# Attention: the order of scores and value products, and where the row maxima are negated

### Which function is being tuned?

```python
Q = split_heads(x @ Wq + bq)
K = split_heads(x @ Wk + bk)
V = split_heads(x @ Wv + bv)
scores = jnp.einsum('bhqd,bhkd->bhqk', Q, K) * scale
# mask: 0 where |i - j| <= 64 or i == 0 or j == 0, else -inf
scores = scores + longformer_mask(S)[None, None]
attn = jax.nn.softmax(scores, axis=-1)
out = jnp.einsum('bhqk,bhkd->bhqd', attn, V)
```

### What does the change do?

TensorE's order in a step changes in two places: the value products stand behind the first and the fifth exponent product and the two scores that follow, where they stood behind the second and the sixth exponent product. The two operations that negate the maxima become three on GpSimd, between its selects for the third and the fourth key tile. VectorE transposes the negated maxima of a step behind the second maximum of the next step. ScalarE copies the output of the step before behind the seventh exponential, where that stood behind the eighth.

```diff
--- before.py
+++ after.py
@@ -419,6 +419,7 @@
         mx = sb("mx", [P, 2, HQ, NT])
         nm = sb("nm", [P, 2, HQ * NT], F32R)
         mt = sb("mt", [P, 2, 32])
+        rest = sb("rest", [P, HQ * NT])
         junk = sb("junk_s", [P, RING, S], BF16)
         pt = [sb(f"pt{i}", [P, 2, HQ, S if i == 0 else 2 * SIDE]) for i in range(NT)]
         on = sb("on", [P, 2, S])
@@ -433,6 +434,7 @@
         sc_s = sem("a_sc")
         mx_s = sem("a_mx")
         neg_s = sem("a_neg")
+        rest_s = sem("a_rest")
         mt_s = sem("a_mt")
         st_s = sem("a_st")
         exp_s = sem("a_exp")
@@ -478,6 +480,18 @@
                                                   fill=0.0, base=sign * (n % 2) * WIN, channel_multiplier=-sign)
                     last.then_inc(sel_s, 1)
 
+                def negated(u):
+
+                    pool.wait_ge(mx_s, (u + 1) * SG)
+                    if u >= 1:
+                        pool.wait_ge(mt_s, u)
+                    m = mx[:, u % 2].rearrange("p h j -> p (h j)")
+                    pool.tensor_scalar(nm[:, 0], m, -1.0, None, ALU.mult).then_inc(neg_s, 1)
+                    pool.wait_ge(neg_s, 2 * u + 1)
+                    pool.tensor_tensor(rest[:], m, nm[:, 0].bitcast(F32), ALU.add).then_inc(rest_s, 1)
+                    pool.wait_ge(rest_s, u + 1)
+                    pool.tensor_scalar(nm[:, 1], rest[:], -1.0, None, ALU.mult).then_inc(neg_s, 1)
+
                 def take_v(u):
                     b, t = u // UB, u % UB
                     if u >= 2:
@@ -488,10 +502,15 @@
 
                 pool.memset(vx[:], 1.0).then_inc(ones_s, 1)
                 pool.wait_ge(ones_s, 1)
+                negated(0)
+                negated(1)
                 for u in range(NU):
                     take_v(u)
-                    for i in range(1, NT):
-                        near_only(u, i)
+                    near_only(u, 1)
+                    near_only(u, 2)
+                    if u + 2 < NU:
+                        negated(u + 2)
+                    near_only(u, 3)
 
             @block.sync
             def _(sp):
@@ -552,12 +571,11 @@
                         n, m = (S, mask[:, 0:S]) if j == 0 else (WZ[j], mask[:, S:S + WZ[j]])
                         dve.tensor_tensor_reduce(junk[:, (u * SG + g) % RING, 0:n], ps_s[:, (u * SG + g) % RING, 0:n], m, 1.0, -3e38, ALU.add, ALU.max,
                                                  mx[:, u % 2, h, j:j + 1]).then_inc(mx_s, 1)
-                    dve.wait_ge(mx_s, (u + 1) * SG)
-                    m = mx[:, u % 2].rearrange("p h j -> p (h j)")
-                    dve.tensor_scalar(nm[:, 0], m, -1.0, None, ALU.mult).then_inc(neg_s, 1)
-                    dve.wait_ge(neg_s, 2 * u + 1)
-                    dve.scalar_tensor_tensor(out=nm[:, 1], in0=m, scalar=-1.0, in1=nm[:, 0].bitcast(F32),
-                                             op0=ALU.mult, op1=ALU.subtract).then_inc(neg_s, 1)
+                        if u >= 1 and g == 1:
+                            turn(u - 1)
+
+                def turn(u):
+
                     dve.wait_ge(neg_s, 2 * u + 2)
                     if u >= 2:
                         dve.wait_ge(m_in[(u - 2) % SL], ((u - 2) // SL + 1) * 16 * MROWS)
@@ -570,6 +588,8 @@
 
                 for u in range(NU):
                     maxima(u)
+                    if u == NU - 1:
+                        turn(u)
                     if u >= 9 and u % UB == 1:
                         reciprocals((u - 9) // UB)
                 reciprocals(B - 2)
@@ -604,7 +624,7 @@
                         elif i == NT - 1:
                             dst, src = dst[:, :, 0:WZ[i]], src[:, :, 0:WZ[i]]
                         act.activation(dst, src, ACT.Exp, scale=SCALE).then_inc(exp_s, 1)
-                        if n == 7 and u >= 1:
+                        if n == 6 and u >= 1:
                             out_rows(u - 1)
                         if n == 5 and u + 1 < NU:
                             far_rows(u + 1)
@@ -627,6 +647,12 @@
                     out = ps_s[:, n % RING]
                     out = out.rearrange("p (k c) -> p k c", c=P) if j == 0 else out[:, 0:WZ[j]]
                     pe.matmul(out, q, k, start=True, stop=True).then_inc(sc_s, 1)
+
+                def scores(u, n):
+
+                    if u < NU:
+                        score(u, 2 * n)
+                        score(u, 2 * n + 1)
 
                 def exponents(u, n):
 
@@ -694,13 +720,14 @@
                         score(u, g)
                 for u in range(NU):
                     for n in range(SJ):
-                        if u + 2 < NU:
-                            score(u + 2, 2 * n)
-                            score(u + 2, 2 * n + 1)
+                        if n not in (1, 5):
+                            scores(u + 2, n)
                         exponents(u, n)
-                        if u >= 1 and n in (1, 5):
-                            times_v(u - 1, n // 2)
-                            times_v(u - 1, n // 2 + 1)
+                        if n in (0, 4):
+                            scores(u + 2, n + 1)
+                            if u >= 1:
+                                times_v(u - 1, n // 2)
+                                times_v(u - 1, n // 2 + 1)
                 for i in range(NT):
                     times_v(NU - 1, i)
```

### Where does the old version spend its time?

How to read it: one execution, slowest core, us unless ns; L and a number is a source line. 1 busy time by engine, 2 the same in 40 slices (tenths; PEclk the granted TensorE clock), 3 DMA queues, 4 the chain that set the end, 5 groups by cost and what they waited for, 6 DMA issues and landing times. The chain is left out here.

```text
span 1311.0 us, 23503 instructions
## 1 busy us (share of the span) xinstructions
PE 1176.8 (90%) x8906; PEld 969.1 (74%) x8906; DVE 866.9 (66%) x2246; ACT 607.0 (46%) x959; POOL 608.6 (46%) x698
## 2 busy tenths in 40 slices
PE   0997799999999627999997799999999999999997
PEld 0885566666666426988886588888888888888886
DVE  7895577777777146856887766667676667666641
ACT  1340466666666524443221554445555555454442
POOL 8000244444444544522000467666666666665654
PEclk9997799999999967899998799999999999999999
DMA  2589476677675276410031443443444344444311
GB/s 90 196 284 148 118 119 107 111 122 113 112 113 88 69 218 180 126 53 17 33 125 42 155 120 97 122 128 121 129 124 122 101 127 102 124 128 105 105 33 17
DMA packets 62350, 149.09 MB, mean 114 GB/s; under 512 B 14992, under 2 KB 31776, under 8 KB 52896
## 3 DMA queue, kind: packets, MB, share of 16 engines
q1 hardware_dynamic: 49584, 128.72, 38.2%
q0 software_dynamic: 12656, 18.90, 8.1%
HBM read 104.73 MB, written 42.34 MB: 112 GB/s over the span
## 5 line engine op out<-in xcount | busy, mean ns | idle before, releaser
L553 DVE CUSTOM_DVE_ANT_0 junk_s<-ps_s,mask 128x258 bf16<-128x258 f32 (+2 forms) x512 | 210.1, 471 | 91.3 <-PE ps_s L629 91.0
L1779 POOL TENSOR_TENSOR h_lo<-h,h_hi 128x512 fp32r<-128x512 f32 x128 | 177.3, 1398 | 129.5 <-ACT h_hi L1815 129.2
L606 ACT ACTIVATE pt<-ps_p 128x516 f32<-128x516 f32 (+2 forms) x256 | 173.1, 680 | 109.6 <-PE ps_p L650 78.9
L477 POOL TENSOR_SCALAR_AFFINE_SELECT pt<-pt 128x256 f32<-128x256 f32 x352 | 132.2, 415 | 187.1 <-ACT pt L606 187.1
L1889 PE MATMUL ps_gu<-xt_hi,w_hi 128*128 128x512 f32 x512 | 203.8, 398 | 2.1 <-DVE xt_lo L1838 2.1
L1889 PE MATMUL ps_gu<-xt_lo,w_hi 128*128 128x512 f32 x512 | 201.1, 393 | 0.0
L1889 PE MATMUL ps_gu<-xt_hi,w_lo 128*128 128x512 f32 x512 | 200.6, 392 | 0.0
L1854 DVE TENSOR_TENSOR h<-ge,ps_gu 128x512 f32<-128x512 f32 x128 | 87.9, 686 | 169.5 <-ACT ge L1809 156.1
L1716 DVE TENSOR_TENSOR w_lo<-w,w_hi 128x768 fp32r<-128x768 f32 x128 | 173.8, 1362 | 31.3 <-ACT w_hi L1711 27.8
L629 PE MATMUL ps_s<-ks,qs 96*128 96x258 f32 (+2 forms) x512 | 166.9, 372 | 17.6 <-PEq L191 9.0
L1788 POOL DMA_INDIRECT out<-ys,idx x64 | 127.3, 1989 | 72.3 <-ACT ys L1825 57.4
(11 more groups left out here) (220 smaller groups left out, 2412.2 us busy)
## 6 DMA issues: line engine op xcount, KB each, us to landing
w<-in_We SPq DMA_DIRECT2D x48, 1024.0 KB, 4.9
qk_parts<-qk SPq DMA_DIRECT2D x8, 2064.0 KB, 7.8
qs<-qk_parts SPq DMA_DIRECT2D x96, 129.0 KB, 3.9
ks<-qk_parts SPq DMA_DIRECT2D x96, 129.0 KB, 5.6
x<-in_x SPq DMA_DIRECT2D x16, 512.0 KB, 8.1
attn_t<-on SPq DMA_DIRECT2D x32, 256.0 KB, 5.7
ot<-attn_t SPq DMA_DIRECT2D x16, 256.0 KB, 4.5
rd<-rden SPq DMA_DIRECT2D x16, 256.0 KB, 4.1
```

The source lines that it names most:

```text
L477: last = pool.affine_select(out=part, in_=part, pattern=[[0, HQ], [sign, WIN]], compare_op=ALU.is_ge, fill=0.0, base=sign * (n % 2) * WIN, ...
L553: dve.tensor_tensor_reduce(junk[:, (u * SG + g) % RING, 0:n], ps_s[:, (u * SG + g) % RING, 0:n], m, 1.0, -3e38, ALU.add, ALU.max, mx[:, u ...
L606: act.activation(dst, src, ACT.Exp, scale=SCALE).then_inc(exp_s, 1)
L1779: pool.tensor_tensor(h_lo[:, m], h32[:, (e * KI + m) % HB], h_hi[:, m].bitcast(F32), ALU.subtract).then_inc(hlo_s, 1)
```

### How long did it take before?

| | |
|---|---|
| time, median of 3 runs (lowest, highest) | 1311.2 us (1307.7, 1317.17) |
| profiled execution: its own time, its span | 1312.74 us, 1311.0 us |
| busy over the span: PE, weight loads, DVE, ACT, POOL | 90%, 74%, 66%, 46%, 46% |
| busy in 260 to 300 us, inside the attention: PE, weight loads, DVE, ACT, POOL | 38.88, 25.21, 29.16, 25.52, 17.91 us of 40 |
| clock granted to TensorE in 260 to 300 us | 1.00 |

### What did the forecast say?

The prediction took the loop between TensorE and VectorE, through three score buffers, to set the attention step, with neither engine full. Saving 0.45 to 0.56 us in 30 steps, 14 to 17 us, gave 1296 us, between 1284 and 1310.

### Did it help?

Run time stayed within half a per cent, down by 0.42%.

The changed kernel takes 1304.38 us (median of 20 runs, 1299.52 to 1313.41) beside 1310.18 us for the kernel before (20 runs): ratio 0.9958, 95% interval 0.994 to 0.9976. The gain is 5.8 us, or 0.4%. A second comparison, on another occasion, gave 0.9946 (0.992 to 0.9971). The profiled execution has a span of 1302.1 us, against 1311.0 us.

What follows compares the result with a forecast made beforehand.

Steps and rivals of the forecast that it cites:

- The forecast gain of 14 to 17 us: Whole attention stage: 0.45 to 0.56 us saved in each of 30 steps, giving 1296 us.
- The chance of 0.56: Chance given to faster by over 1%; within 1% got 0.34, slower by over 1% got 0.10.
- the right wait: End of a step: negations and transpose delay the first new maximum; TensorE, held at the fourth score, idles 0.56 us.
- The term: Fourth score sent without waiting for negations and transpose: 0.45 to 0.56 us gained a step.
- I give it nothing, within 0.1 us either way: TensorE's reordering: no added work, second and sixth exponentials about 2 us later on ScalarE with idle time; no effect.
- below 1.1 us: GpSimd's three negation operations: cost less than 1.1 us and come back while two maxima run.
- The rival: Negations queue behind GpSimd's selects, over 1.5 us late: about 0.7 us more a step, 1332 us; slower by over 1%: 0.10.

### Why was the prediction wrong?

The direction and the range held: 1296 us was forecast, 1284 to 1310 us, and 1304.38 us came. The upper end of that range is the time of the kernel before, so it would have held for almost any gain. The forecast gain of 14 to 17 us did not: it was 5.8 us. The chance of 0.56 was on a gain over 1%, and the gain was 0.4%.

**What gains: the right wait, somewhat too large.** The prediction said that the negations and the transpose at the end of a step hold the first new maximum back, and that TensorE pays for it with 0.56 us at the fourth score. That is the main cause of the gain. With this half of the change alone, TensorE's order left as it was, a step went from 9.76 to 9.38 us and the kernel to 1299.06 us, ratio 0.9927 (0.9895 to 0.996), and TensorE's waits for maxima in 200 us fell from 26.8 to 18.1 us. The term was set at 0.45 to 0.56 us and measured 0.38 us. Two readings in it were off, in opposite directions. The 0.56 us are the wait of TensorE's weight load in one step, and the matmul ahead of it was still under way for part of that: in that step the matmuls of the third and the fourth score took 1.03 us together, in a step of the changed kernel 0.64 us, so 0.39 us were there to be gained. The 0.16 us for which the weight load still waits cost nothing that the trace shows, as the two matmuls now run back to back. And some steps waited longer, up to 0.9 us: in the mean of 20 steps, from the start of the third matmul to the modelled end of the fourth, 1.13 us became 0.68 us, 0.45 us less. With the same work left on VectorE, but as late, a step took 9.32 us, 0.44 us less than before. With the negations on GpSimd some 0.06 us of that are lost, where a new wait stands: in some steps the maxima come back late, ScalarE waited 7.3 us in 200 us for that DMA, and TensorE's weight loads 2.0 us for ScalarE's copy. With the work on VectorE ScalarE waited too, 6.6 us, but TensorE's weight loads only 0.3 us for it.

**The step that failed: "I give it nothing, within 0.1 us either way".** This was said of the new order, on the ground that it adds no work and that ScalarE has idle time. The new order alone made the kernel slower, 1319.13 us against 1309.55 us, ratio 1.0062 (1.0039 to 1.0085), and a step 10.00 us long. The second exponential waits for a product that now stands behind the value products; ScalarE's idle time ahead of it grew to 2.78 us, and TensorE, with two PSUM buffers for these products, then waits at its weight load, 0.28 us, ahead of the fourth of them. In the whole change that wait costs 0.23 us of a step, by VectorE's maxima, whose ninth needs a score behind that product: in the mean of 20 steps it starts 0.58 us behind the eighth, and 0.35 us without the wait. Idle time of ScalarE over the whole step says nothing about that one exponential. With the first of the two changed places put back (the first value products behind the second exponent product again), the rest of the change kept, the kernel took 1299.6 us, ratio 0.9909 (0.988 to 0.9939), and a step 9.34 us instead of 9.48 us. So the new order takes back part of what the late transpose gains: 4.8 us by these times, of the 8 to 11 us by which the gain fell short.

**Where the rest went, in numbers.** The 0.13 us between these two steps are 3.8 us in some 29 steps. In the last two steps, which have no scores to hide the delay behind, the time from the last but one of ScalarE's small copies into the queries, one a step, to the last copy of an output was 20.69 us (422.80 to 443.49 us) with the whole change and 19.84 us (419.88 to 439.72 us) with the first place put back, another 0.85 us. Together 4.7 us, and the two times, 1304.38 and 1299.6 us, are 4.8 us apart; the spread of the runs is larger than 0.1 us, so that close an agreement is in part luck. When the exponent product was moved between the two value products, TensorE's wait for the exponential vanished and the last two steps took 19.76 us (422.26 to 442.02 us), but a step only fell to 9.43 us. The starts of VectorE's maxima, in the mean of 20 steps, tell the parts. The 0.13 us are 0.23 us lost to that wait, less 0.10 us by which the whole change is quicker between the fourth and the fifth score (1.68 us, 1.79 us with the first place put back). With the exponent product moved the 0.23 us were gone, and the stretch between the fourth and the fifth score took 1.88 us, with the same products in an order that changes kind once more. So that the second exponential's late start costs 0.23 us a step is shown; why the stretch ahead of it gets 0.10 us shorter was not looked into.

**The two halves don't add up, and that is seen too.** Alone they are worth -0.38 and +0.24 us a step, together -0.28 and not -0.14 us. The starts of the maxima tell where the 0.14 us lie. From the last maximum of a step to the first of the next it is 1.07 us before and 1.18 us with the new order alone, but 0.61 us with the late transpose alone and 0.63 us with both: 0.09 us of the order's loss falls away once the transpose is late. The other 0.05 us lie between the first and the fifth maximum (4.00 us before, 3.89 with the new order alone, 4.06 with the late transpose alone, 3.91 with both), where TensorE waits for ScalarE's copy of the late maxima in the kernel without the new order. The order puts that copy later in the step; ScalarE's wait for the DMA is 7.3 us in 200 us without it and all but absent with it (none in one run of the whole change, 0.4 us once in the other). No run takes that wait away by itself, so this last part is read from the waits, not shown by an experiment.

**GpSimd.** The prediction put its three operations below 1.1 us. They take 0.89 us, and VectorE waits 0.24 us for them in time that it has to spare. The rival, that they come back over 1.5 us late, did not occur. But they were not needed: with all three operations left on VectorE and only put behind the second maximum, in the old order, the kernel took 1298.52 us, ratio 0.9894 (0.9861 to 0.9928).

### What carries over to other kernels?

When two engines wait for each other in turn through a small ring, look for work of one that stands just ahead of what the other waits for, and move it into the stretch in which the first sits idle; moving it to a third engine may add nothing. A reordering that adds no work isn't free: follow each consumer's first input, here one exponential that came 2 us later, to the next instruction that needs its buffer. What a wait is worth is bounded by what its engine still does meanwhile, so look at the matmuls beside a weight load that waits (here 0.56 us of waiting were worth 0.39 us) before the whole of it is written down as a gain.

### What was not expected of the hardware?

TensorE's weight loads stand still for a fixed time where the kind of product changes, the same in every run while the granted clock is 1.00: 0.30 us ahead of the products that read a single partition, and 0.52 us ahead of whatever follows them, value products or, where an exponent product was moved there, exponent products. That isn't idle time of the engine: in the changed kernel the next weight load starts 0.07 us before the modelled end of the matmuls ahead (302.88 us, and 302.21 us with 0.74 us of matmuls). Its cost is smaller than the gap: with one more such change in a step, a gap of 0.36 us, the stretch in which it lies got 0.19 us longer than in the whole change (1.88 and 1.68 us, mean of 20 steps).

GpSimd's operations on 128x16 elements took 0.25, 0.22 and 0.25 us; the two that they replace took 0.17 us each on VectorE.

With the negations and the late transpose alone, and with all of that work late on VectorE, TensorE's granted clock fell near the end of the attention: 0.86 and 0.77 between 430 and 440 us, a mean of its two levels, 1.2 and 2.4 GHz. Eight of the last value products took 1.08 us there, where eight of the same took 0.64 us at the end of the attention of the kernel before (granted clock 1.00 between 440 and 450 us). In all three TensorE's weight loads had stood still for 1.47 us ahead of the last value products, so these traces don't show what decides it. It took some of the gain back in those two profiled executions: in the first, the last value products ran 1.6 us longer than in the kernel before (from the end of the last idle time to the last output copy 4.51 against 2.87 us).
